# Double-buffered normalised rows, later plan steps and earlier index loads in a graph-attention kernel

**Trace summary.** The page is one execution under the profiler, slowest core; times in us unless marked ns, Lnnn a source line. Parts: engine busy times, 40 slices in busy tenths (PEclk is TensorE's granted clock), DMA queues, the critical chain, the costliest instruction groups (busy, mean ns, idle before and its releaser), DMA issues. The chain is left out here.

```text
span 2906.7 us, 60657 instructions
## 1 busy us (share of the span) xinstructions
PE 1888.9 (65%) x16605; PEld 1551.4 (53%) x16606; DVE 1759.1 (61%) x4758; ACT 1404.1 (48%) x2753; POOL 1768.1 (61%) x1883
## 2 busy tenths in 40 slices
PE   5446666656666666665666665666567039999890
PEld 4335455545455555554554554555455038998780
DVE  5447767767676776776777676677677121113626
ACT  2425445545554554554555454455453016666762
POOL 0377777777777777777777777777772733003405
PEclk9667687778777777777877877877778569999995
DMA  4455656556566655656656565665662484225636
GB/s 163 159 153 178 194 185 200 169 184 202 167 202 189 187 182 189 203 171 189 202 176 191 183 188 181 190 196 169 189 203 69 147 305 157 70 69 155 203 96 182
DMA packets 227868, 507.96 MB, mean 175 GB/s; under 512 B 43004, under 2 KB 145258, under 8 KB 221278
## 3 DMA queue, kind: packets, MB, share of 16 engines
q0 software_dynamic: 89088, 250.06, 30.1%
q1 hardware_dynamic: 102384, 218.29, 21.5%
q10 hardware_dynamic: 36236, 38.13, 3.7%
HBM read 420.51 MB, written 87.46 MB: 175 GB/s over the span
## 5 line engine op out<-in xcount | busy, mean ns | idle before, releaser
L852 POOL DMA_INDIRECT arena<-table,idx x1639 | 1555.3, 949 | 539.1 <-issue 484.3
L1298 PE MATMUL bank<-arena 128*128 128x264 f32 x3528 | 1022.7, 446 | 59.5 <-issue 59.0
L1298 PEld LDWEIGHTS bank<-arena 128*128 128x128 f32 x3528 | 752.3, 223 | 210.6 <-issue 62.1
L1006 DVE TENSOR_TENSOR arena<-arena,bank 128x1024 f32<-128x1024 f32 x441 | 513.7, 1209 | 9.0 <-DVE end_lo L954 4.7
L1202 ACT ACTIVATE apart<-arena 128x512 f32<-128x512 int32 x441 | 307.0, 717 | 48.7 <-DMA arena<-dst_pad 18.0
L1620 POOL DMA_INDIRECT taken<-queue_out,slot x98 | 99.9, 1019 | 360.1 <-DVEq L1731 213.0
L1210 ACT ACTIVATE arena<-apart,one 128x512 bf16<-128x512 f32 x441 | 302.5, 706 | 0.0
L1191 ACT CAST arena<-to_node_b 128x512 f32<-128x512 bf16 x441 | 240.5, 615 | 120.4 <-PE bank L1298 109.7
L1267 PE MATMUL bank<-ident,a_src 128*96 128x128 f32 x147 | 52.7, 358 | 372.6 <-DVE a_src L933 372.6
L922 DVE TENSOR_TENSOR to_node_b<-arena,bank 128x1536 bf16<-128x1536 f32 x150 | 262.0, 1749 | 12.3 <-DVE end_lo L954 9.9
L1688 DVE TENSOR_TENSOR rows_out<-bank,b_b 128x256 f32<-128x256 f32 x114 | 48.4, 424 | 351.9 <-DMA queue_out<-rows_out 326.3
(11 more groups left out here) (271 smaller groups left out, 2564.3 us busy)
## 6 DMA issues: line engine op xcount, KB each, us to landing
arena<-dst_pad SPq DMA_DIRECT2D x49, 2304.0 KB
arena<-table,idx POOLq DMA_INDIRECT x1639
queue_in<-zeros SPq DMA_DIRECT2D x49, 384.0 KB, 3.7
arena<-in_L_ffn_w_dram ACTq DMA_DIRECT2D x32, 512.0 KB, 11.2
rows_in<-queue_in SPq DMA_DIRECT2D x114, 128.0 KB
queue_out<-rows_out ACTq DMA_DIRECT2D x114, 128.0 KB
queue_out<-zeros SPq DMA_DIRECT2D x49, 256.0 KB, 4.5
xy<-xy_out SPq DMA_DIRECT2D x49, 256.0 KB
```

The costliest lines, as they stand in the source:

```text
L852: nc.gpsimd.indirect_dma_start(rows[p][:, s, :], None, table[:, :], bass.IndirectOffsetOnAxis(ap=idx[:, p, s:s + 1], axis=0)).then_inc(row ...
L1006: nc.vector.tensor_tensor(r, r, prob[:, s, :].unsqueeze(3).to_broadcast([P, GS, H, HD]), ALU.mult).then_inc(weighted, 1)
L1298: done = nc.tensor.matmul(ps_sum, to_node[:, s, :], rows[p][:, s, :], start=(s == 0), stop=(s == W - 1))
```

**Starting point.**

- time, median of 3 runs: 2906.76 us (2904.91 to 2913.85)
- profiled execution, its own time: 2908.53 us
- span of its trace: 2906.7 us
- PE busy: 1888.9 us (65%)
- DVE busy: 1759.1 us (61%)
- POOL busy: 1768.1 us (61%)
- POOL, L852, 1639 gathers: 1555.3 us busy, 949 ns each; idle before them 539.1 us, of which 484.3 us "issue"
- first and last start of an L852 gather: 116.7 us, 2199.1 us

**Reference program.**

```python
def gnn(x, src, dst, W, att_src, att_dst, bias):       # x is layer-normalised
    h = einsum('nf,fhd->nhd', x, W)
    a_src, a_dst = sum(h * att_src, -1), sum(h * att_dst, -1)
    e = leaky_relu(a_src[src] + a_dst[dst], 0.2)
    alpha = softmax of e over the edges of each dst
    return relu(segment_sum(h[src] * alpha, dst) + bias)

x = x + gnn(layernorm(x), ...)
x = x + moe(layernorm(x), ...)                         # 16 experts, top 2
```

**Change tried.**

`xn` holds two groups of tiles in place of one, and VectorE waits for the turn of the tile two groups back. The four plan steps stand later in VectorE's queue, and the three products that they wait for stand behind tiles 16, 24 and 32 in place of 8, 15 and 22. In attention, SyncE issues the first index loads and the first load of `dst_b` before the three constants. VectorE clears only `starts` before it reads the first indices, and clears the other buffers after it has given GpSimd the first `idx`. GpSimd waits for the cleared rows just before it writes to the part of the buffer that is cleared.

```diff
--- before.py
+++ after.py
@@ -163,7 +163,7 @@
 
         xs = spare(NB * D).rearrange("p (b d) -> p b d", d=D)
         hall = spare(NB * WCOL).rearrange("p (b r) -> p b r", r=WCOL)
-        xn = spare(B1 * D).rearrange("p (b d) -> p b d", b=B1)
+        xn = spare(2 * B1 * D).rearrange("p (b d) -> p b d", b=2 * B1)
         xnT = spare(2 * D).rearrange("p (b c n) -> p b c n", b=2, c=DC)
         upper_f = sb("upper_f", [P, P])
         iota_e = sb("iota_e", [P, NB])
@@ -366,8 +366,8 @@
                 own.settle()
                 for j in range(B1):
                     t = k * B1 + j
-                    after(dve, xn_turned, (k - 1) * B1 + j + 1)
-                    nc.vector.tensor_scalar(xn[:, j, :], xs[:, t, :], mean[:, t:t + 1], rstd[:, t:t + 1],
+                    after(dve, xn_turned, (k - 2) * B1 + j + 1)
+                    nc.vector.tensor_scalar(xn[:, t % (2 * B1), :], xs[:, t, :], mean[:, t:t + 1], rstd[:, t:t + 1],
                                             ALU.subtract, ALU.mult).then_inc(xn_ready, 1)
 
             def find_edges():
@@ -463,20 +463,22 @@
             measure(0)
             measure(1)
             normalise(0)
-            find_edges()
             measure(2)
             normalise(1)
-            count_windows()
             measure(3)
             normalise(2)
-            list_windows()
+            find_edges()
             measure(4)
             normalise(3)
+            count_windows()
+            measure(5)
+            normalise(4)
+            list_windows()
+            measure(6)
+            normalise(5)
             spread_windows()
-            for k in range(5, NK):
-                measure(k)
-                normalise(k - 1)
-            normalise(NK - 1)
+            normalise(6)
+            assert NK == 7
             dve.wait_ge(hrow_ready, NB)
             own.do(nc.vector.tensor_copy(adst[:], hall[:, :, TROW:WCOL]))
             own.do(nc.vector.tensor_copy(adst_parts[:, 0, :, :], hall[:, :, TROW:WCOL]))
@@ -524,7 +526,7 @@
                 pe.wait_ge(xn_ready, t + 1)
                 after(pe, xnT_ready, t - 1)
                 for c in range(DC):
-                    done = nc.tensor.transpose(ps_turn[t % 2][:, c * P:(c + 1) * P], xn[:, t % B1, c * P:(c + 1) * P], ident[:])
+                    done = nc.tensor.transpose(ps_turn[t % 2][:, c * P:(c + 1) * P], xn[:, t % (2 * B1), c * P:(c + 1) * P], ident[:])
                 done.then_inc(xn_turned, 1)
 
             def spread_facts():
@@ -553,11 +555,11 @@
                     done = nc.tensor.matmul(ps_proj[t % 2][:, 0:WCOL], xnT[:, t % 2, c, :], w_sb[:, c, :],
                                             start=(c == 0), stop=(c == DC - 1))
                 done.then_inc(projected, 1)
-                if t == 8:
+                if t == 16:
                     turn_edges()
-                elif t == 15:
+                elif t == 24:
                     spread_facts()
-                elif t == 22:
+                elif t == 32:
                     turn_windows()
 
 
@@ -753,10 +755,6 @@
 
         @block.sync
         def _(sp):
-            sp.dma_start(bias_b[:], bias.rearrange("(o d) -> o d", o=1).partition_broadcast(P)).then_inc(consts, 16)
-            sp.dma_start(gate_bb[:], gate_b.rearrange("(o d) -> o d", o=1).partition_broadcast(P)).then_inc(consts, 16)
-            sp.dma_start(gate_sb[:], gate_w.rearrange("(c p) x -> p c x", p=P)).then_inc(consts, 16)
-
             def first_edge(j):
                 return sp.value_load(plan[0:1, 0, bass.ds(j, 1)], min_val=0, max_val=E)
 
@@ -804,6 +802,9 @@
             load_ends(0, 0)
             load_ends(1, 1)
             load_dst(0)
+            sp.dma_start(bias_b[:], bias.rearrange("(o d) -> o d", o=1).partition_broadcast(P)).then_inc(consts, 16)
+            sp.dma_start(gate_bb[:], gate_b.rearrange("(o d) -> o d", o=1).partition_broadcast(P)).then_inc(consts, 16)
+            sp.dma_start(gate_sb[:], gate_w.rearrange("(c p) x -> p c x", p=P)).then_inc(consts, 16)
             for p in range(2):
                 sp.wait_ge(ends_read, p + 1)
                 load_ends(2 + p, p)
@@ -840,9 +841,6 @@
         @block.gpsimd
         def _(pool):
             nc.gpsimd.memset(zeros[:], 0.0).then_inc(zeros_made, 1)
-            pool.wait_ge(filled, 2)
-            nc.gpsimd.sem_inc(pool_filled, 1)
-
             def gather(j, p, k, final):
                 slots = pool.value_load(plan[0:1, 1, bass.ds(j, 1)], min_val=LEAST_SLOTS + 1, max_val=W)
                 pool.wait_ge(idx_ready, j + 1)
@@ -854,6 +852,9 @@
                                                  ).then_inc(rows_gathered[p][s // TH], 16)
 
                 for i in range(NT):
+                    if isinstance(j, int) and j == 0 and (i + 1) * TH > LEAST_SLOTS:
+                        pool.wait_ge(filled, 3)
+                        nc.gpsimd.sem_inc(pool_filled, 1)
                     if not (isinstance(j, int) and j < 2):
                         pool.wait_ge(group_summed, NG * (j - 2) + (i + 1) * (TH // GS))
                         nc.gpsimd.sem_inc(pool_filled, 1)
@@ -878,17 +879,8 @@
 
         @block.vector
         def _(dve):
-            for p in range(2):
-                nc.vector.memset(rows[p][:, LEAST_SLOTS:W, :], 0.0).then_inc(filled, 1)
-            nc.vector.memset(chosen[:], 0.0).then_inc(filled, 1)
-            nc.vector.memset(part["row"][:], 1.0).then_inc(part_steps, 1)
-            nc.vector.memset(acc[:], 0.0).then_inc(filled, 1)
-            nc.vector.memset(vals[:], 0.0).then_inc(filled, 1)
-            nc.vector.memset(top[:], 0.0).then_inc(filled, 1)
-            nc.vector.memset(end_lo[:], 0.0).then_inc(filled, 1)
             nc.vector.memset(starts[:], 1.0).then_inc(filled, 1)
-            nc.vector.memset(x_in[:], 0.0).then_inc(filled, 1)
-            dve.wait_ge(filled, FILLED)
+            dve.wait_ge(filled, 1)
 
             def read_ends(j, p, k):
 
@@ -1158,6 +1150,16 @@
 
             read_ends(0, 0, 0)
             take(0, 0)
+            for p in range(2):
+                nc.vector.memset(rows[p][:, LEAST_SLOTS:W, :], 0.0).then_inc(filled, 1)
+            nc.vector.memset(chosen[:], 0.0).then_inc(filled, 1)
+            nc.vector.memset(part["row"][:], 1.0).then_inc(part_steps, 1)
+            nc.vector.memset(acc[:], 0.0).then_inc(filled, 1)
+            nc.vector.memset(vals[:], 0.0).then_inc(filled, 1)
+            nc.vector.memset(top[:], 0.0).then_inc(filled, 1)
+            nc.vector.memset(end_lo[:], 0.0).then_inc(filled, 1)
+            nc.vector.memset(x_in[:], 0.0).then_inc(filled, 1)
+            dve.wait_ge(filled, FILLED)
             read_ends(1, 1, 0)
             for i in range(NT):
                 edges_to_nodes(0, 0, i)
```

**After the run.** Change in run time: -0.23%.

The changed kernel takes 2900.20 us (median of 20 runs, 2894.88 to 2906.55) against 2906.89 us before (20 runs, 2902.35 to 2913.85). The ratio is 0.9977, with a 95% interval of 0.9968 to 0.9985: 6.7 us faster, where 16 were forecast.

A forecast was written before the change was run, and what follows sets the result against it. TensorE was taken to pace the build, and nearly unbroken gathers to carry the first gather's gain to the end. The sum was 2906.8 - 20 + 4.5 = 2891 us, range 2883 to 2899.

The forecast's parts named there:

- The stalls of the build, 20 us, go: Build: three TensorE stalls before ScalarE's copies, and the slower tiles behind them, nearly all go; 20 us taken off.
- The constants now wait behind the dst broadcast, 4.5 us lost: Opening of attention: TensorE's queue first waits for constants issued behind the broadcast, delaying first indices and gather; 4.5 us added.
- overtake it: Opening of attention: alternative case where the constants pass the dst broadcast; the sum is then 2887 us.
- The gathers run nearly without a break, so what the first one gains the end gains: Attention's gathers up to 2200 us: any gain at the first gather reaches the end, giving 2891 us.
- The feared lower clock in the unbroken build: Build: long unbroken work lowers TensorE's clock, some 28 tiles take about 1.1 us more each; 2921 us; slower: 0.04.

**Why the prediction was wrong, point by point.**

**The main cause.** 2891 us had been forecast, and 2900.2 were measured. The change brings the first gather 15.0 us forward (20.8 us from the build, less 5.8 us in the opening of attention), but by the medians only 6.7 us reach the end. What is missing is lost while GpSimd gathers, mostly as waits on TensorE. In the two profiled executions the stage of the gathers is 5.5 us longer after, and waits on TensorE beyond the usual spacing of 0.30 us are 5.3 of it. Over eight profiled kernels, variants of these two, the time from first to last gather varied from 2075.6 to 2092.2 us, the waits on TensorE in it from 32.7 to 52.5, and the rest only from 2038.5 to 2042.9. With TensorE's sums cut to half their columns in both kernels, 11.4 of 14.9 us reached the end in place of 6.7 of 15.0. Each of these waits (108 over 0.5 us) stood two windows behind rows that landed late, so that VectorE had waited 6.0 us or more for them. In the one of them that was followed through, TensorE stood idle meanwhile, its granted clock fell from 1.00 to 0.50, and eight sums then took 3.8 us in place of 2.0.

**"The stalls of the build, 20 us, go": right.** Three stalls of TensorE and the slow tiles behind them went, and the build ends 20.8 us earlier, at a granted clock of 1.00 from tile 2 on. The Trainium skill, "TensorE: Matmul & The Clock Gate", Part 1, says that recent activity releases the clock and idling brings it down; the trace of the build agrees, since the tiles behind a stall of 4.56 us took 2.18 us and those of the unbroken run 1.08. The new build in front of the unchanged attention stage made the kernel 12.2 us faster (2895.07 against 2907.24 us).

**"The constants now wait behind the dst broadcast, 4.5 us lost": right in its mechanism, 5.8 us measured.** They did not overtake it, which would have lost nothing: they landed 7.8 to 8.3 us after issue, where they had taken 2.4 to 2.7, and TensorE's queue begins with a wait for them. With the constants issued before the broadcast the first gather came 5.5 us earlier and the kernel took 2894.85 us in place of 2900.20. The Trainium skill, "DMA: Bandwidth & Descriptors", section "Queues, rings and completion order", says that each DMA engine takes the descriptors of a queue in ring order; these landing times agree. The new opening alone, behind the old build, is a loss of 9.0 us.

**"The gathers run nearly without a break, so what the first one gains the end gains": this step failed.** It put the loss between the first gather and the end at nothing, and by the medians it was 8.3 us. The page of before showed 539.1 us of idle time in front of the gathers, 484.3 of it issue. The remaining 54.8 were passed over; 41.0 of them were waits on TensorE, eleven of them 1.4 to 4.2 us long. These waits are not a constant: they were 48.2 us after the change. Nor was the share that arrived. A pause of 17.9 us ahead of the first indices of the changed kernel made it 8.9 us slower, and one of 23.4 us at its start 11.9 us slower, but the 5.5 us that the order of the constants is worth arrived whole (5.4 us), and the new opening behind the old build put the first gather 7.0 us later and the end 9.0.

**The feared lower clock in the unbroken build did not come:** its products ran at 1.00 from 24.9 to 80.9 us. That this is paid back in attention was tried as a theory: but with a pause behind the same build the loss was gone (first gather 2.8 us later than before the change, end 1.9 later), and with a pause ahead of it too (8.3 and 4.6 later), so the unbroken run by itself isn't the cause.

**What stays open.** Why an early start meets more waits is not settled. Two things make up such a wait, and neither was varied alone. The first is rows that land late. In the case followed through, SyncE had issued the 2304 KB broadcast of the next window's destinations 9.1 us ahead of the copy that waited, and only 1.1 us ahead of it where the same rows came in time; that the broadcast holds the rows up is likely but not shown, as no run moved it. The number of late windows alone does not explain the loss: it was 17 before and 16 after. The second is TensorE's clock behind them. From the late copy to the gather that waits it took 36.5 us on average in the kernel with the fewest waits and 37.5 in the one with the most, at granted clocks of 0.682 and 0.669. Over whole executions, too, clock and time go together: over 23 executions of the kernel before they correlate with -0.66, and over 20 of the changed kernel with -0.71. The mean clock over the span was 0.781 to 0.783 in the kernels with full sums and no pause (means of 6 to 23 executions each) and 0.785 to 0.786 in the three with one; an estimate from this is about 17 us less at the lower level (0.003 x 2 x 2900). But the pauses did not act alike. The new build with the old opening and a pause of 21.0 us took only 1.8 us more than without it; its first gather came 1.2 us later than that of the kernel before the change, and it was still 10.6 us faster. So the time of the first gather does not by itself tell the end. And 3.5 us of the loss were left with the sums cut to half.

**What to carry to other kernels.**

Before gains of stages in a row are added up, read every releaser in front of the leading engine of the stage behind, the small ones too. Here a second engine ended only 41 of 539 us of its idle time, and more than half of a head start of 15.0 us was lost. Then follow one such wait back to its start: here it began with rows that landed late, two windows earlier. A queue in which an engine's first instruction waits for a small load is no place to put a large load ahead of it; here 5.8 us hung on three issue lines. Split such a two-part change and time each half: one half here gained 12.2 us and the other lost 9.0.

**What the runs showed of the hardware that was not expected.**

For the last rows of some windows VectorE waited 1.4 us or less, for those of others (15 to 17 in an execution of 49 windows) 6 to 11 us, and in the case followed through TensorE's clock fell to its lower level meanwhile. Pauses of 18 to 23 us early in the kernel went together with a slightly higher mean clock (0.785 to 0.786 in place of 0.781 to 0.783) and cost only 1.8, 8.9 and 11.9 us at the end. In the gathers' stage TensorE's eight sums took 2.0 us at the upper level and 3.8 at the lower, and the same program on the same data spread over 11 to 13 us from one execution to the next (both for the kernel before and for the changed one).
